# First cross attention: one key and one value tile in every head, context blocks in five slots, batches written out

## What was changed

The change acts in the first cross attention alone. The context lies in five slots of 16 KB in place of four blocks, and a batch's blocks take the next four slots in turn. Each step from 0 to 56 computes one value tile, and the prologue computes seven in place of eight. The first block of batch 1 is loaded at step 4, and each later one behind the key tile that last used its slot. The halves of the next batch's blocks are rounded, summed and split at steps 5, 6 and 9 to 14 of a batch, the rounding on ScalarE now ahead of the key tile's read. All loops over the batches are written out on every engine.

```diff
-        ctx_raw = overlay("ctx_raw", 36 * KB, [P, NZB, KD, ZB])
-        ctx_hi = overlay("ctx_hi", 4 * KB, [P, NZB, KD, ZB], F32R)
-        ctx_lo = overlay("ctx_lo", 36 * KB, [P, NZB, KD, ZB], F32R)
+        CTX_AT = [(4 + 8 * n, 36 + 8 * n) for n in range(4)] + [(84, 92)]
+        ctx_raw = [overlay(f"ctx_raw{n}", lo * KB, [P, KD, ZB]) for n, (hi, lo) in enumerate(CTX_AT)]
+        ctx_hi = [overlay(f"ctx_hi{n}", hi * KB, [P, KD, ZB], F32R) for n, (hi, lo) in enumerate(CTX_AT)]
+        ctx_lo = [overlay(f"ctx_lo{n}", lo * KB, [P, KD, ZB], F32R) for n, (hi, lo) in enumerate(CTX_AT)]
...
-        def value_tiles(i):
-
-            i = i % H
-            return ([i], 1) if i < 8 else ([], 0) if i < 12 else ([2 * i - 24, 2 * i - 23], 0)
...
+        HEADS = B * H
+        FIRST_V = ZC // 2 - 1
+        PROLOGUE = NZB + FIRST_V
+        SLOTS = len(CTX_AT)
...
+        def k_of(s):
+
+            return divmod(NZB + s, NZB) if s < HEADS - NZB else None
...
+        def v_of(s):
+
+            n = FIRST_V + s
+            return (n // ZC, n // (ZC // 2) % 2, n % (ZC // 2)) if n < B * ZC else None
...
+        def slot_of(batch, j):
+
+            return (batch * NZB + j) % SLOTS
...
+        CONTEXT_AT = {5: 0, 6: 1, 9: 2, 10: 3, 11: 4, 12: 5, 13: 6, 14: 7}
+
+        def context_part(s):
+
+            batch, n = s // H + 1, CONTEXT_AT.get(s % H)
+            return (batch, n) if n is not None and batch < B else None
...
-            with sp.Fori(0, B - 1) as b:
-                for i in range(2, H + 2):
-                    move_k(b * H + (NZB + i), (i // 4 + 1) % G, i % 4)
-                    if 8 <= i < 8 + NZB:
-                        j = i - 8
-                        wait_in_loop(kv_tile, b * 2 * H + (PROLOGUE + tiles_before(i) + 1))
-                        sp.dma_start(ctx_raw[:, j], a["ctxT"][bass.ds(b + 1, 1), j].rearrange("o p k z -> (o p) k z"))\
-                          .then_inc(ctx_loaded[j], 16)
...
+            for s in range(2, HEADS - NZB):
+                move_k(NZB + s)
+                if s == 4:
+                    sp.wait_ge(zeros_stored, 2 * (TILES + 1) * 16)
+                    load_context(NZB)
+                n = s // H * NZB + s % H - 8 + SLOTS
+                if 8 <= s % H < 8 + NZB and n < B * NZB:
+                    sp.wait_ge(kv_tile, k_number(s) + 1)
+                    load_context(n)
...
-            with pool.Fori(0, B - 1) as b:
-                queries(b * G + 2, b, 2, b * 2 * NZB + 2 * NZB)
-                queries(b * G + 3, b, 3, b * 2 * NZB + 2 * NZB)
-                for half in range(2):
-                    for n in range(half * NZB, (half + 1) * NZB):
-                        split_context(b * 2 * NZB + (2 * NZB + n), n)
-                    queries(b * G + (G + half), b + 1, half, b * 2 * NZB + (2 * NZB + (half + 1) * NZB))
-            queries((B - 1) * G + 2, B - 1, 2, B * 2 * NZB)
-            queries((B - 1) * G + 3, B - 1, 3, B * 2 * NZB)
+            splits = 2 * NZB
+            for s in range(HEADS):
+                if s % 4 == 0 and s // 4 + 1 < B * G:
+                    queries(s // 4 + 1, splits)
+                if context_part(s):
+                    split_context(*context_part(s))
+                    splits += 1
...
                 j, k = n // 2, slice(n % 2 * 2, n % 2 * 2 + 2)
+                at = slot_of(batch, j)
...
-                if before:
-                    probs_read(s - 1, 0)
-                if project:
-                    k_tile(b * G + (i // 4 + 1), tile, (i // 4 + 1) % G, i % 4)
-                if more_context and 10 <= i <= 13:
-                    context_rounded(b + 1, 2 * (i - 10) + 1)
-                if before:
-                    probs_read(s - 1, 2)
-                if scores:
-                    exps(s, i)
-                if more_context and 9 <= i <= 12:
-
-                    context_rounded(b + 1, 2 * (i - 9))
+                act.activation(ctx_hi[at][:, k], ctx_raw[at][:, k], ACT.Copy).then_inc(ctx_hi_made, 1)
...
+            for s in range(HEADS + 2):
+                if s >= 2:
+                    partial_output(s - 2)
+                if 1 <= s <= HEADS:
+                    probs_read(s - 1, 0)
+                if context_part(s):
+                    context_rounded(*context_part(s))
+                if k_of(s):
+                    k_tile(k_number(s), *k_of(s))
+                if 1 <= s <= HEADS:
+                    probs_read(s - 1, 2)
...
-                    for k, v in enumerate(value_tiles(i)[0]):
-                        v_tile(tile + (1 + k if project else k), v, value_tiles(i)[1])
...
+                if v_of(s):
+                    batch, pair, v = v_of(s)
+                    v_tile(v_number(s), v, pair)
...
-                if project:
-                    if i % H >= 12:
-
-                        pe.wait_ge(ctx_split, n * 2 + (2 * NZB + 2 * (i % H - 12) + 2))
-                    if last_was_v:
-                        wait_v(v0)
-                    else:
-                        pe.wait_ge(k_read, s + NZB)
-                    project_k(tile, (i // 4 + 1) % G, i % 4)
-                if before:
-                    values(s - 1, i - 1, n + (i - 1) // 4, 0)
-                    turn_probs(s - 1, 2)
-                    values(s - 1, i - 1, n + (i - 1) // 4, 1)
-                    turn_probs(s - 1, 3)
-                if vt:
-                    pe.wait_ge(k_read, s + (NZB + 1))
-                    project_v(tile + 1, vt[0], pair)
-                if before:
-                    values(s - 1, i - 1, n + (i - 1) // 4, 2)
-                if len(vt) > 1:
-                    wait_v(v0 + 1)
-                    project_v(tile + 2, vt[1], pair)
-                if before:
-                    values(s - 1, i - 1, n + (i - 1) // 4, 3)
...
+                project_v(3 * j + 1, 0, 0, 2 * j)
+                if 2 * j + 1 < FIRST_V:
+                    project_v(3 * j + 2, 0, 0, 2 * j + 1)
...
-            wait_v(ZC // 2)
-            head(0, 0, 0, PROLOGUE, ZC // 2, before=False, partial=False)
-            head(1, 1, 0, PROLOGUE + tiles_before(1), ZC // 2 + values_before(1), partial=False)
-            with pe.Fori(0, B - 1) as b:
-                for i in range(2, H + 2):
-                    head(b * H + i, i, b * G, b * 2 * H + (PROLOGUE + tiles_before(i)),
-                         b * H + (ZC // 2 + values_before(i)))
-            for i in range(2, H + 2):
-                head((B - 1) * H + i, i, (B - 1) * G, (B - 1) * 2 * H + PROLOGUE + tiles_before(i),
-                     (B - 1) * H + ZC // 2 + values_before(i), before=i <= H, scores=i < H, project=i < H - G,
-                     more_values=i < 8)
+            pe.wait_ge(v_read, FIRST_V)
+            for s in range(HEADS + 2):
...
+                if k_of(s):
+                    n, j = k_of(s)
+                    if n % G == 0:
+                        pe.wait_ge(ctx_split, n // G * 2 * NZB + 2 * j + 2)
+                    if s >= 1 and v_of(s - 1):
+                        pe.wait_ge(v_read, FIRST_V + s)
+                    else:
+                        pe.wait_ge(k_read, NZB + s)
+                    project_k(k_number(s), n, j)
...
+                    values(s - 1, (s - 1) % H, (s - 1) // 4, 0)
+                    turn_probs(s - 1, 2)
+                    values(s - 1, (s - 1) % H, (s - 1) // 4, 1)
+                    turn_probs(s - 1, 3)
+                if v_of(s):
+                    batch, pair, v = v_of(s)
+                    if pair == 0 and v % 2 == 0:
+                        pe.wait_ge(ctx_split, batch * 2 * NZB + v + 2)
+                    pe.wait_ge(k_read, NZB + s + 1)
+                    project_v(v_number(s), batch, pair, v)
...
+                    values(s - 1, (s - 1) % H, (s - 1) // 4, 2)
+                    values(s - 1, (s - 1) % H, (s - 1) // 4, 3)
```

More of the change, by code:

```diff
@@ L422, in build, with k_number, v_number @@
         NORMS = ["n0", "n1", "n2", "n3", "n4", "n5"]
-        def value_tiles(i):
-            i = i % H
-            return ([i], 1) if i < 8 else ([], 0) if i < 12 else ([2 * i - 24, 2 * i - 23], 0)
[L432 to L442, removed]
+        HEADS = B * H
[7 more added lines that the diff above has]
+            return (n // ZC, n // (ZC // 2) % 2, n % (ZC // 2)) if n < B * ZC else None
+        def k_number(s):
+            return PROLOGUE + s + min(s, B * ZC - FIRST_V)
+        def v_number(s):
+            return PROLOGUE + 2 * s + 1
+        LAST_TILES = B * (G * NZB + ZC)
+        def slot_of(batch, j):
[4 more added lines that the diff above has]
+            return (batch, n) if n is not None and batch < B else None
         def kv_bank(tile):
-            return tile % 8 if isinstance(tile, int) and tile < PROLOGUE else 7
+            return tile % 8 if tile < PROLOGUE else 7
         block = ctx.enter_context(nc.Block())
@@ L466, in _, with load_context, move_k @@
             sp.dma_start(w_raw[:], a["w_kv0"]).then_inc(w_loaded, 16)
+            def load_context(n):
```

(141 more changed lines are left out.)

22 lines of the change are left out of this document (2 added, 20 removed).

## The program it belongs to

```python
xn = layernorm(x)                                   # x: (4, 128, 512)
Q = xn @ Wq.T + bq                                  # ctx: (4, 2048, 512)
K = ctx @ Wk.T + bk
V = ctx @ Wv.T + bv
scores = einsum("bhqd,bhkd->bhqk", Q / sqrt(32), K) # 16 heads
m = max(scores, axis=-1, keepdims=True)
e = exp(scores - m)
attn_weight = e / (sum(e, axis=-1, keepdims=True) + 1e-10)
attn = einsum("bhqk,bhkd->bhqd", attn_weight, V)
x = x + concat(attn) @ Wo.T + bo
...
```

## Baseline

| | before |
|---|---|
| median of three runs | 1672.35 us |
| the profiled execution, its span | 1666.9 us |
| TensorE busy over the span | 1543.3 us, 93% |
| VectorE, ScalarE, GpSimd busy | 638.4, 518.7, 207.9 us |
| TensorE's share of the chain that ended last | 86% |
| scores of the first and the last head start at | 63.3 and about 759 us |

### Profiler output for the unedited kernel

One profiled execution on the slowest core, in us unless ns is written; L12 is line 12 of the kernel. 1 busy time (PEld: TensorE's weight loads), 2 busy tenths in 40 slices (PEclk: granted clock), 3 DMA queues, 4 the chain that ended last, 5 costly groups with the idle time before them and its releaser, 6 DMA issues.

```text
span 1666.9 us, 26551 instructions
## 1 busy us (share of the span) xinstructions
PE 1543.3 (93%) x10356; PEld 1091.6 (65%) x10356; DVE 638.4 (38%) x1112; ACT 518.7 (31%) x1054; POOL 207.9 (12%) x360
## 2 busy tenths in 40 slices
PE   7999999999999999998997889999999989787798
PEld 5876676757676677754457457777777646443686
DVE  5244633454445534444668320000000025436333
ACT  3244533453344534443343101111111114224111
POOL 4211511123111511100011010000000002102000
PEclk9999999999999999999898869999999989999799
DMA  5141201131012201133000535777787510100174
GB/s 217 52 158 54 95 19 27 26 110 37 21 26 69 84 17 27 25 132 140 1 0 16 217 128 208 281 301 265 293 310 263 210 49 1 76 1 1 39 250 172
DMA packets 43131, 184.05 MB, mean 110 GB/s; under 512 B 7576, under 2 KB 7704, under 8 KB 27680
## 3 DMA queue, kind: packets, MB, share of 16 engines
q1 hardware_dynamic: 42400, 180.62, 30.3%
q0 software_dynamic: 640, 2.10, 0.3%
HBM read 156.47 MB, written 9.44 MB: 100 GB/s over the span
## 4 chain that ended last, share of the span: by engine, by line
PE 86%; DVE 7%; ACT 3%; issue 2%; POOL 2%; DMA 0%; DVEq 0%; SPq 0%; ACTq 0%
PE ps L1791 9%; PE ps L1801 9%; PE ps L1578 8%; PE ps L1532 8%; PE ps L1507 8%; PE ps L1533 7%; PE ps L1534 7%; PE ps L1499 6%; PE ps L1569 6%; PE ps L1589 4%; PE ps L1782 3%; PE ps L1932 2%; POOL arena L682 2%; PE ps L1491 1%; ACT probs L739 1%
## 5 line engine op out<-in xcount | busy, mean ns | idle before, releaser
L1054 DVE TENSOR_REDUCE negmax<-ps 128x1 f32<-128x1024 f32 x128 | 151.2, 1220 | 70.7 <-PE ps L1569 70.5
L1791 PEld LDWEIGHTS ps<-arena,w1q 128*128 128x128 f32 x1408 | 162.3, 192 | 16.1 <-issue 16.1
L1791 PE MATMUL ps<-arena,w1q 128*128 128x128 f32 x1408 | 162.6, 275 | 0.0
L1578 PEld LDWEIGHTS ps<-ident,probs 128*128 128x128 f32 x1024 | 112.2, 144 | 75.2 <-issue 74.7
L1578 PE MATMUL ps<-ident,probs 128*128 128x128 f32 x1024 | 158.7, 289 | 0.1
L1801 PE MATMUL ps<-arena 128*128 128x512 f32 x352 | 158.3, 592 | 0.0
L1062 DVE COPY probsT<-ps 128x512 f32<-128x512 f32 x128 | 87.9, 686 | 177.9 <-PE ps L1578 177.5
L1532 PE MATMUL ps<-w_hi,ctx_hi 128*128 128x256 f32 x512 | 149.5, 292 | 6.8 <-DVE V L1046 6.0
L739 ACT ACTIVATE probs<-ps,negmax 128x1024 f32<-128x1024 f32 x128 | 141.6, 1113 | 18.5 <-PE ps L1578 18.5
L1534 PE MATMUL ps<-w_hi,ctx_lo 128*128 128x256 f32 x512 | 144.8, 283 | 0.0
L1533 PE MATMUL ps<-w_lo,ctx_hi 128*128 128x256 f32 x512 | 144.8, 283 | 0.0
(11 more groups left out here) (247 smaller groups left out, 2306.7 us busy)
## 6 DMA issues: line engine op xcount, KB each, us to landing
w1q<-in_w SPq DMA_DIRECT2D x44, 1026.0 KB, 5.5
arena<-in_w SPq DMA_DIRECT2D x44, 1024.0 KB, 7.5
ctx_raw<-in_ctxT SPq DMA_DIRECT2D x16, 1024.0 KB, 5.0
K_rows<-K_tile SPq DMA_DIRECT2D x256, 64.0 KB, 2.0
tokens_at<-zeros SPq DMA_DIRECT2D x24, 256.0 KB, 3.2
arena<-tokens_at SPq DMA_DIRECT2D x22, 256.0 KB, 3.4
arena<-in_wg SPq DMA_DIRECT2D x11, 512.0 KB, 3.5
arena<-in_wu SPq DMA_DIRECT2D x11, 512.0 KB, 4.4
```

The costliest lines, as they stand in the source:

```text
L1054: ins = dve.tensor_reduce(negmax[:, i % 2, 1 + c:2 + c], ps[:, 2 * c:2 * c + 2], AX.XY, ALU.max)
L1578: ins = pe.transpose(ps[:, 4 + q % 2, (c % 4) * P:(c % 4 + 1) * P], probs[:, c * P:(c + 1) * P], ident[:])
L1791: ins = pe.matmul(ps[:, q % 2, m * P:(m + 1) * P], w1q[q][:, k * FQ + m * P:k * FQ + (m + 1) * P], xg[:, k], start=(k == 0), stop=(k == KD ...
```

## Timing with the edit

Change in run time: -3.1%.

The kernel after takes 1619.32 us (median of four runs, 1617.89 to 1623.37) against 1673.65 us for the kernel before: a ratio of 0.9687, 95% interval 0.9652 to 0.9722, or 54 us less. The profiled execution of after took 1623.37 us, its span is 1621.6 us against 1666.9 us, so the two traces show 45 of the 54 us. In after a span is 1.8 us under the time of its run; the profiled run of after is the slowest of its four, and by its span that of before was faster than the median.

The account below looks back on a forecast made before the run. TensorE was taken to bound the first cross attention. Gains of 41 us (even heads), 13 us (loops) and 2 us (last batch and prologue) sum to 56 us; less a few microseconds, the forecast was 1620 us, from 1607 to 1637.

Parts of the forecast that it names:

- main cause: First cross attention, heads 8 to 15: spreading value tiles evenly saves 13.8 us per batch in three batches, 41 us.
- allowance: Whole kernel: a few microseconds taken off the summed gain of 56 us for possible new waits or clock losses.
- Why an even head is worth so much: Heads with a key tile alone end waiting for ScalarE's probabilities: 9.61 us against 10.41 us with a value tile too.
- fifth slot: Context buffers of the first cross attention: a fifth slot has the next batch's first block there in time; not priced separately.
- Loops written out: Loops over batches: four gaps of 7.7 us plus 2 x 2.7 us for heads behind back edges, a gain of 13 us.
- The rival: Written-out code of 48 heads: each pays 1.3 us for late instructions, giving 1682 us; chance of slower 0.03.
- Batch 3 and the prologue: Last batch and prologue trade a value tile: prologue loses about 2.9 us, head 56 grows by 0.8, a 2 us gain.

## Afterwards

### Why the prediction was right, and which of its steps missed

The forecast was 1620 us, and 1619.32 us were measured. Its main cause holds. Two of its smaller terms were too high, one of them with the wrong sign in this trace, and a general allowance made up for part of it. That the total lands within 1 us is partly luck: the interval of the ratio leaves a gain of 46.5 to 58 us, and the two traces show 45.

**The main cause is the even spread of the value tiles.** The forecast gave it 41 us, from 97.1 us for the eight heads of a batch that have a key tile alone or two value tiles, against 8 x 10.41 us for even ones. In the traces these heads, 8 to 15 of batches 0 to 2, fall from 97.5, 99.5 and 96.3 us to 83.3, 84.2 and 83.3 us, 42.5 us in all. A kernel with the old order of tiles and every loop written out still takes 95.2 to 96.4 us for them, at a granted clock of 1.00 in two of the batches: about 12 us per batch, 36 us in three, are waits and not clock; the other 6 us go with a lower clock in the trace of before, 0.95 to 0.98 over these heads. That kernel takes 1658.4 us, ratio 0.9938, and the kernel after 0.9687, so about 42 us by the ratios are neither loop nor branch (the ends of the two intervals leave 32 to 52). They are the even order together with the fifth slot and the context work moved with it. Putting the value tiles alone back unevenly into the kernel after, three of every four moved tiles of a batch, gave 1650.17 us, 30 us more by the ratios, with runs from 1638 to 1662. The new place of ScalarE's rounding ahead of its read of the key tile was not tested alone.

**Why an even head is worth so much** was told only in part. It was said that a head with a key tile alone ends by waiting for ScalarE's exponentials. A head has in fact two places where TensorE needs something else to do: one behind the first two turns, while VectorE takes the maxima of the new scores and then copies the turned (transposed) probabilities, and one behind the fourth, while ScalarE takes the exponentials. The key tile covers the first, the value tile the second. In the kernel with uneven value tiles, with the key tile moved from the first to the second place, the scores no longer waited (1.14 us in place of 2.22) but the values did, by 1.01 us, and the head took 8.7 us where 7.5 were expected. A value tile of 2.95 us of matmuls thus costs 0.8 us as the only one beside a key tile (left out of heads 9 to 11 of batch 0, 41.6 us of heads 9 to 12 became 39.1) and 3.8 us as the second one (left out of heads 12 to 15, 58.2 us became 42.9 in batch 2). Four tiles moved from the dear place to the cheap one save 4 x (3.8 - 0.8) = 12 us per batch, as much as the traces show between the kernel with loops written out and the kernel after.

**The fifth slot** was called what brings the first block in time, and no price was put on it. With four slots and the same even order the kernel took 1637.33 us: ratio 0.9812 against 0.9687, so 18 (traces) to 21 us (ratios) of the gain need the slot, about half of what the even order brings. The value tile of head 9 then waits 3.52 us for load, rounding, sums and split, and the matmuls behind it run at a granted clock of 0.50 for 3.2 us.

**Loops written out** were put at 13 us: four gaps of 7.7 us, and 2.7 us for each of two heads behind a back edge, the jump to the start of the loop. The kernel before with only its loops written out measured 10.3 us by its ratio, and 11.1 us are seen in the trace of before at the two back edges (heads 17 and 18 took 26.7 us, heads 33 and 34 26.1 us, against 20.8). The term was about 2 us too large for two reasons. Two of the four gaps, 1.1 of the 7.7 us, are not at a back edge and are still there in the kernel after. And the head behind the second back edge took 12.14 us, 1.7 us over an even one and not 2.7. Both heads are long by the clock alone: the mean granted clock is 0.79 over the first and 0.86 over the second (0.50 from 266.92 to 270.00 us), and 13.13 x 0.79 and 12.14 x 0.86 are both 10.4 us. The Trainium skill says in "Runtime: NRT & Kernel Launch", section "Instruction fetch mechanics", that a taken branch whose target lies outside the pages of instructions held at that moment stalls the fetch, as it breaks the sequential prefetch. The traces agree with it: gaps of 3.10 and 3.45 us at the two back edges, and none at heads 18 and 34 in straight code of the same matmuls.

**The rival**, that instructions of straight code would come late by 1.3 us in every head, did not happen: TensorE is busy for all of the 450 us from 100 to 550.

**Batch 3 and the prologue** (the projections ahead of the first scores) trade one value tile, and this was put at a gain of 2 us. This step failed: up to the start of its last head, batch 3 takes 147.15 us in place of 141.54, a loss of 5.6 us. The value tile that moved into head 56 costs 1.1 us (heads 56 and 57 together), near the 0.8 forecast. Most of the rest, 3.7 us, is lower clock: heads 60 and 62, which have no tile to project, take 9.41 and 8.19 us in place of 7.07 and 6.81, and the granted clock is 0.66 from 685 to 695 us. The change need not be its cause. The same two heads take 9.47 and 8.18 us with the loops of before written out and nothing else, and 7.00 and 6.80 us, at a granted clock of 1.00, in the kernel after with uneven value tiles and the moved key tile. And the first heads of two groups take 0.4 us more. In the prologue the 2.9 us did appear: from ScalarE's read of the fourth key tile to the first scores it took 3.8 us, before 6.6. But that read came 2.1 us later in this run, so that the first scores start only 0.8 us earlier. Such a start varies: with seven value tiles in the prologue the five traces have it at 60.61 to 63.14 us, with eight the three traces at 63.26 to 64.68 us.

**The allowance** of 4 us taken off the gain for clock losses and new waits covers about half of these two misses; the sum without it was 1616 us. The rest is within what the medians and the traces differ by.

### What to carry to other kernels

Where two engines hand work to and fro in every step, filler work has a price by its place: the piece that covers a wait is nearly free (0.8 us here for 2.95 us of matmuls), the second one in the same place costs its full length and the wait for its buffer (3.8 us). So count the holes of a step and spread independent work one piece per hole; one more buffer is worth its memory if without it a piece would not be ready for its hole (18 to 21 us here). Look for such waits by the mean of a group (2.22 against 1.14 us for the same matmuls) and by the length of a step from start to start, not by the busy share, which was 95 and 96% over the uneven heads of batches 0 and 1 before the change.

### What the runs showed of the hardware

- The cost of waits can be paid in clock too, though not in every execution. Before the change the granted clock was 0.94 from 250 to 400 us, although TensorE was busy for 143.67 of 150 us; after it, 1.00. With only the loops written out it was 1.00 over heads 8 to 15 of batches 1 and 2, although TensorE was idle there for 4.4 us of 95. In the trace without the value tiles of heads 9 to 11 the clock was 1.00 in batch 0 and 0.96 in batches 1 and 2 for the same work, 80.75 against 83.92 us, so that in this execution leaving out work made the stretch slower than the 83.3 us of the full one. The Trainium skill says in "TensorE: Matmul & The Clock Gate", Part 1, that the gate goes by how busy TensorE has been and has a full and a half rate. The kernel with four slots agrees with it: behind a gap of 3.52 us its matmuls come 0.21 us apart in place of 0.12, at a granted clock of 0.50.
- Runs scatter with the clock: the kernel after with uneven value tiles took 1637.81, 1646.46, 1653.87 and 1662.4 us at mean granted clocks of 0.967, 0.962, 0.957 and 0.954, the one with four slots 1636.66 to 1638.47 us at 0.959 to 0.960. What sets when such a drop comes, between two batches of like work, was not found out.
- The first heads of some groups of four took 10.77 to 10.95 us in the kernel after, 0.4 to 0.5 over the rest, seven times. TensorE's last weight loads of their scores wait for the rows of the last key tile: the scores of head 24 start at 311.51, its last two weight loads come at 311.97 behind a wait for these rows, the tile's four moves are issued from 307.00 over 2.41 us, and one lands about 2.0 us after its issue. The margin is a few tenths of a microsecond; batch 0 met it in every group, and so did all batches of the kernel without the value tiles of heads 9 to 11.
